# Time mixing: one subtraction for both feature halves, the first token's bonus as bias columns

### Which function is being tuned?

```python
w = -jnp.exp(time_decay)                 # u = time_first, the first token's bonus
def step(carry, kv):
    aa, bb, pp = carry
    kk, vv = kv
    ww = u + kk
    p = jnp.maximum(pp, ww)
    e1 = jnp.exp(pp - p)
    e2 = jnp.exp(ww - p)
    out = (e1 * aa + e2 * vv) / (e1 * bb + e2)
    ww2 = w + pp
    p2 = jnp.maximum(ww2, kk)
    e1b = jnp.exp(ww2 - p2)
    e2b = jnp.exp(kk - p2)
    return ((e1b * aa + e2b * vv, e1b * bb + e2b, p2), out)
```

### What does the change do?

One VectorE subtraction over both feature halves makes h = K - pp, without the bonus; before, two instructions of one half each made h = K + bonus - pp. ScalarE adds what is missing by the bias of each Relu: exp(time_decay) for the state's pair, the bonus for the output's pair. The bias is a column of a feature half, so the output's pair, before two instructions of 128x512, is now four of 128x256. The constants neg_wcol and neg_first replace limit and neg_limit at the start of the layer. The counts of two semaphores follow.

```diff
-        rest, wcol, limit, neg_limit = sb("rest", [P, 3, DC]), sb("wcol", [P, DC]), sb("limit", [P, DC]), sb("neg_limit", [P, DC])
+        rest, wcol, neg_wcol, neg_first = sb("rest", [P, 3, DC]), sb("wcol", [P, DC]), sb("neg_wcol", [P, DC]), sb("neg_first", [P, DC])
...
             def exponents(b):
-                act.wait_ge(h_ready, DC * (b + 1))
+                act.wait_ge(h_ready, b + 1)
                 if b:
                     act.wait_ge(ex_ready, b)
                 for c in range(DC):
-                    nc.scalar.activation(arg[:, 0, 0, c, :], h[b % 2][:, c, :], ACT.Relu, bias=neg_limit[:, c:c + 1]).then_inc(arg_ready, 1)
-                    nc.scalar.activation(arg[:, 0, 1, c, :], h[b % 2][:, c, :], ACT.Relu, bias=limit[:, c:c + 1], scale=-1.0).then_inc(arg_ready, 1)
-                nc.scalar.activation(arg[:, 1, 0], h[b % 2][:], ACT.Relu).then_inc(arg_ready, 1)
-                nc.scalar.activation(arg[:, 1, 1], h[b % 2][:], ACT.Relu, scale=-1.0).then_inc(arg_ready, 1)
+                    nc.scalar.activation(arg[:, 0, 0, c, :], h[b % 2][:, c, :], ACT.Relu, bias=wcol[:, c:c + 1]).then_inc(arg_ready, 1)
+                    nc.scalar.activation(arg[:, 0, 1, c, :], h[b % 2][:, c, :], ACT.Relu, bias=neg_wcol[:, c:c + 1], scale=-1.0).then_inc(arg_ready, 1)
+                    nc.scalar.activation(arg[:, 1, 0, c, :], h[b % 2][:, c, :], ACT.Relu, bias=cols[:, 4, c:c + 1]).then_inc(arg_ready, 1)
+                    nc.scalar.activation(arg[:, 1, 1, c, :], h[b % 2][:, c, :], ACT.Relu, bias=neg_first[:, c:c + 1], scale=-1.0).then_inc(arg_ready, 1)
...
             def maxima(b):
...
                 dve.wait_ge(pp_ready, DC * (b + 1))
-                for c in range(DC):
-                    nc.vector.scalar_tensor_tensor(h[b % 2][:, c, :], K[b % 2][:, c * S:(c + 1) * S], cols[:, 4, c:c + 1], pp[b % 2][:, c, 0:S],
-                                                   ALU.add, ALU.subtract).then_inc(h_ready, 1)
+                nc.vector.tensor_tensor(h[b % 2][:], halves(K[b % 2]), pp[b % 2][:, :, 0:S], ALU.subtract).then_inc(h_ready, 1)
...
-            ch.did(nc.vector.tensor_tensor(limit[:], cols[:, 4, :], wcol[:], ALU.subtract)).see()
-            ch.did(nc.vector.tensor_scalar(neg_limit[:], limit[:], -1.0, None, ALU.mult))
+            ch.did(nc.vector.tensor_scalar(neg_first[:], cols[:, 4, :], -1.0, None, ALU.mult)).see()
+            ch.did(nc.vector.tensor_scalar(neg_wcol[:], wcol[:], -1.0, None, ALU.mult))
```

More of the change, by code:

```diff
@@ L1415, in exponents @@
                 for c in range(DC):
-                    nc.scalar.activation(arg[:, 0, 0, c, :], h[b % 2][:, c, :], ACT.Relu, bias=neg_limit[:, c:c + 1]).then_inc(arg_ready, 1)
-                    nc.scalar.activation(arg[:, 0, 1, c, :], h[b % 2][:, c, :], ACT.Relu, bias=limit[:, c:c + 1], scale=-1.0).then_inc(arg_ready, 1)
-                nc.scalar.activation(arg[:, 1, 0], h[b % 2][:], ACT.Relu).then_inc(arg_ready, 1)
-                nc.scalar.activation(arg[:, 1, 1], h[b % 2][:], ACT.Relu, scale=-1.0).then_inc(arg_ready, 1)
+                    nc.scalar.activation(arg[:, 0, 0, c, :], h[b % 2][:, c, :], ACT.Relu, bias=wcol[:, c:c + 1]).then_inc(arg_ready, 1)
+                    nc.scalar.activation(arg[:, 0, 1, c, :], h[b % 2][:, c, :], ACT.Relu, bias=neg_wcol[:, c:c + 1], scale=-1.0).then_inc(arg_ready, 1)
+                    nc.scalar.activation(arg[:, 1, 0, c, :], h[b % 2][:, c, :], ACT.Relu, bias=cols[:, 4, c:c + 1]).then_inc(arg_ready, 1)
+                    nc.scalar.activation(arg[:, 1, 1, c, :], h[b % 2][:, c, :], ACT.Relu, bias=neg_first[:, c:c + 1], scale=-1.0).then_inc(arg_ready, 1)
             def exponentials(b):
-                act.wait_ge(arg_ready, 6 * (b + 1))
+                act.wait_ge(arg_ready, 4 * DC * (b + 1))
                 if b > 1:
@@ L1486, in keys @@
                 if b > 1:
-                    pe.wait_ge(h_ready, DC * (b - 1))
+                    pe.wait_ge(h_ready, b - 1)
                 project(b, 0, K[b % 2], k_raw)
@@ L1528, in maxima @@
                 if b > 1:
-                    dve.wait_ge(arg_ready, 6 * (b - 1))
+                    dve.wait_ge(arg_ready, 4 * DC * (b - 1))
                 for c in range(DC):
```

### What did one profiled run look like?

How to read it: one execution, slowest core, us unless ns; L and a number is a source line. 1 busy time by engine, 2 the same in 40 slices (tenths; PEclk the granted TensorE clock), 3 DMA queues, 4 the chain that set the end, 5 groups by cost and what they waited for, 6 DMA issues and landing times. The chain is left out here.

```text
span 3246.2 us, 58324 instructions
## 1 busy us (share of the span) xinstructions
PE 2757.6 (85%) x20822; PEld 2106.6 (65%) x20823; DVE 2091.5 (64%) x3807; ACT 1632.5 (50%) x2796; POOL 696.5 (21%) x674
## 2 busy tenths in 40 slices
PE   4999879996857799999869999779999898377899
PEld 2777654443756688888757777645555555265788
DVE  4555548887323331111169999879999999788544
ACT  1333347785222122222246666579999999288000
POOL 0101103444454100000142332032222220000600
PEclk9999989998888899999989999889999999799899
DMA  3000062222745444444321110011111110044554
GB/s 124 1 1 1 3 235 84 80 80 71 254 155 178 146 143 143 143 144 142 121 65 38 40 40 27 1 42 28 27 28 28 27 29 19 28 188 186 194 190 146
DMA packets 132285, 293.65 MB, mean 90 GB/s; under 512 B 20976, under 2 KB 58864, under 8 KB 123376
## 3 DMA queue, kind: packets, MB, share of 16 engines
q1 hardware_dynamic: 105328, 230.04, 21.4%
q0 software_dynamic: 18048, 52.45, 4.9%
q10 hardware_dynamic: 8704, 8.39, 0.7%
HBM read 185.95 MB, written 104.86 MB: 90 GB/s over the span
## 5 line engine op out<-in xcount | busy, mean ns | idle before, releaser
L1234 ACT ACTIVATE cx_h<-bank,c_b 128x256 f32<-128x256 f32 x288 | 121.0, 471 | 410.9 <-PE bank L1189 410.9
L1855 DVE TENSOR_SCALAR e_low<-bank 128x2048 f32<-128x2048 f32 x128 | 293.4, 2292 | 30.4 <-PE bank L1748 30.4
L1189 PE MATMUL bank<-cx_zT,cx_w 128*128 128x256 f32 x1152 | 263.6, 382 | 2.2 <-DMA cx_w<-cw_dram 1.4
L1200 PE MATMUL bank<-c_w,cx_h 128*128 x1152 | 260.4, 379 | 0.0
L1730 ACT ACTIVATE e_low<-e_low 128x2048 f32<-128x2048 f32 x128 | 244.8, 1912 | 4.1
L1728 ACT ACTIVATE e_low<-e_low 128x2048 f32<-128x2048 f32 x128 | 243.6, 1903 | 0.0
L1189 PEld LDWEIGHTS bank<-cx_zT,cx_w 128*128 128x128 f32 x1152 | 220.8, 192 | 33.4 <-DMA cx_w<-cw_dram 1.8
L2207 PE MATMUL bank<-wout,fd_q 128*128 128x256 f32 x1024 | 224.3, 383 | 19.4 <-DVE fd_q L2226 19.4
L1200 PEld LDWEIGHTS bank<-c_w,cx_h 128*128 128x128 f32 x1152 | 213.4, 190 | 26.1
L2207 PEld LDWEIGHTS bank<-wout,fd_q 128*128 128x128 f32 x1024 | 196.6, 192 | 47.0 <-DVE fd_q L2226 19.7
L1748 PE MATMUL bank<-e_qT,e_kT 32*128 32x256 f32 x2048 | 149.3, 405 | 68.3 <-DVE e_high L1856 67.4
(11 more groups left out here) (358 smaller groups left out, 6371.2 us busy)
## 6 DMA issues: line engine op xcount, KB each, us to landing
cx_w<-cw_dram SPq DMA_DIRECT2D x72, 512.0 KB, 3.3
hidden<-fu_h SPq DMA_DIRECT2D x32, 1024.0 KB, 3.9
fd_h<-hidden SPq DMA_DIRECT2D x32, 1024.0 KB, 5.0
cx_rows<-expert_rows SPq DMA_DIRECT2D x72, 256.0 KB, 3.4
slot_y<-cx_y POOLq DMA_DIRECT2D x72, 256.0 KB, 2.6
X<-x_dram SPq DMA_DIRECT2D x4, 2048.0 KB, 18.0
g_cT<-ctxT_dram SPq DMA_DIRECT2D x32, 256.0 KB, 5.1
queries<-g_qT SPq DMA_DIRECT2D x32, 256.0 KB, 5.4
```

The source lines that it names most:

```text
L1189: last = nc.tensor.matmul(H[k][f // 2][:, (f % 2) * GROUP_ROWS:(f % 2 + 1) * GROUP_ROWS], w1[k][:, c, f * P:(f + 1) * P], zT[k][:, c, :], ...
L1200: last = nc.tensor.matmul(Y[k][:, n * D:(n + 1) * D], h[k][:, f, n * P:(n + 1) * P], w2[:, bass.ds(e, 1), f, :].rearrange("p o d -> p (o d ...
L1855: nc.vector.tensor_scalar(flat(low[n % RING][:]), HEADS4.rearrange("p r s -> p (r s)"), -1.0, 0.0, ALU.mult, ALU.max).then_inc(neg_ready, 1)
```

### What were the times without the change?

| what | value |
|---|---|
| profiled execution | 3247.93 us, span 3246.2 us |
| time mixing, stage | about 1640 to 2110 us of the span |
| VectorE busy, 1800 to 1900 us and 1900 to 2000 us | 98.60 and 98.83 of 100 us |
| TensorE matmul busy, the same stretches | 92.48 and 91.88 of 100 us |
| ScalarE busy, the same stretches | 63.97 and 64.30 of 100 us |
| GpSimd busy, the same stretches | 32.24 and 30.12 of 100 us |
| granted TensorE clock, 1700 to 2000 us | 1.00 |
| start of the turn (L1473, TensorE) in two batches on end | 1859.86 and 1873.54 us |
| start of VectorE's L1560 in two batches on end | 1860.42 and 1874.22 us |

### What was predicted before the run?

A two-batch loop through VectorE, TensorE and ScalarE was taken as the limit: (27.36 + 0.56 - 0.19) / 2 = 13.87 us, 0.18 us longer, 5 to 6 us over 28 to 32 batches. Predicted 3260.0 us, between 3251 and 3267 us.

### Faster or slower?

About level: a run takes 0.23% more time than it did.

The changed kernel takes 3262.77 us, the median of 24 runs (3252.96 to 3270.18), against 3254.54 us (24 runs) of the kernel before: ratio 1.0023, 95% interval 1.0016 to 1.003. It is slower by 5 to 10 us. The profiled execution has a span of 3258.9 us.

What follows compares the result with a forecast made beforehand.

Steps and rivals of the forecast that it cites:

- VectorE, busy for 98.8 of 100 us, was not the only limit: Time mixing: a second chain, through TensorE's turn, ScalarE's logarithm and VectorE's gate, is as long as VectorE's work, without slack.
- ScalarE's term, 0.56 us a batch: Ahead of the logarithm: two Relus of 128x512 become four of 128x256, 1.04 us against 1.60 for four, 0.56 us more.
- VectorE's term, -0.19 us a batch: Making h on VectorE: two halves took 0.88 us together, one 128x512 instruction 0.69 us, so about 0.19 us less a batch.
- both enter the loop once in two batches: Loop from sum into X back to the next: spans two batches, 27.36 us; +0.56 and -0.19 are added once, then halved.
- the forecast 0.18 us a batch: Steady period of the time mixing along the loop: becomes 13.87 us, 0.18 us longer.
- The level: Period of the time mixing before the change: taken as 13.68 us a batch, 27.36 us for the loop's two batches.
- The idle time at the gate: VectorE at the gate: expected to stand idle about 0.4 us a batch, waiting for ScalarE's logarithm.
- The rival, hidden slack of 0.5 us in the loop: Two-batch loop: slack lets VectorE's saving through whole, 32 x 0.19 = 6 us, about 3248.5 us; no chance of its own given.
- The forecast of 5.4 us: Whole kernel: 0.18 us a batch over 28 to 32 steady batches, given in the prediction as 5 to 6 us longer.
- the largest chance, 0.52: Whole time within 0.2% of before: chance 0.52; slower by over 0.2% had 0.40, faster by over 0.2% had 0.08.

### Why was the prediction right?

The main cause of the loss of 5 to 10 us: ScalarE's arguments take 0.56 us more a batch, and they lie on a loop over two batches that was already the longest path. VectorE's shorter subtraction gives back only 0.19 us of it. The loop: VectorE's sum of a batch's output into X releases TensorE's turn (the transposes of a later batch), the projections of V and R follow, R releases ScalarE's arguments and exponentials, its logarithm releases VectorE's gate (the instruction that takes the logarithm off R), and VectorE goes on to a later sum. Two batches took 27.49 us before and 27.85 us after, 0.36 us more, which over the steady part accounts for 4.7 us.

- **That VectorE, busy for 98.8 of 100 us, was not the only limit** was right. With ScalarE's part of the change alone (the output pair's two long Relus as four short ones with a bias column, VectorE's instructions as before), two batches took 28.04 us and the kernel was slower by a ratio of 1.0027 (1.0015 to 1.004).
- **ScalarE's term, 0.56 us a batch**, was right: 28.04 - 27.49 = 0.55 us in that run. What the prediction did not see is that the term has two sources. Halving the tiles without a bias operand cost 0.18 us (two batches 27.67 us); the other 0.38 us are the bias operands, some 0.09 us on each of the four Relus, which took 0.49 us with and 0.40 us without. The sum came out whole since it was read from the state's pair, which has bias columns. By the Trainium skill, page "ScalarE: Activation LUTs", section "What ACT_TABLE_LOAD costs", each per-partition pointer operand of an ACTIVATE adds about 93 ns; the trace agrees (493 against 400 ns).
- **VectorE's term, -0.19 us a batch**, was right: with the one subtraction alone (the output's pair kept as two long Relus, which leaves the bonus out) two batches took 27.30 us, 0.19 us less, ratio 0.999 (0.9981 to 0.9998).
- **That both enter the loop once in two batches** was right. The terms add up: 27.49 + 0.55 - 0.19 = 27.85 us, the measured value. Halved, it is the forecast 0.18 us a batch. The level was read a little low (13.68 us, from two starts of the turn, where the gates of the same batches are 13.80 us apart; two batches give 27.49, not 27.36), which made the forecast period 13.87 us instead of 13.93; the difference was untouched by it.
- **The idle time at the gate**, forecast as 0.4 us a batch, came as 0.54 and 0.14 us in turn, 0.34 us in the mean, against nearly nothing before.
- **The rival, hidden slack of 0.5 us in the loop**, did not hold, but the slack can be made: with only the sum into X moved ahead of the ratio in the changed kernel the loop has slack, the period is 13.48 us, and the kernel is faster than before, ratio 0.9985 (0.9976 to 0.9994).

The size fits less well than the mechanism. The forecast of 5.4 us took 28 to 32 batches in the steady state; the traces of both kernels have 26 distances between gates before the last, shorter batches, and 13 pairs of 0.36 us are 4.7 us. The medians of the 24 runs each differ by 8.2 us, and the ratio says 5.2 to 9.8 us. So the forecast lies at the lower end, helped a little by too high a count, and the loop leaves at least 0.5 us unexplained. For the other six kernels the same sum over 26 distances lies inside the interval of the ratio, as 7.2 us in 4.9 to 13.0 us with ScalarE's part alone. The stated range, 3251 to 3267 us, would also have held a time that did not change, so the mechanism rests on the runs and not on the time; the ratio, 1.0023, lies just beyond the 0.2% within which the largest chance, 0.52, was put.

One profiled execution of each kernel does not tell where the rest comes from. The changed kernel's trace is 12.7 us longer, but 9.0 us of this lie ahead of the time mixing, in code that is the same: its first VectorE constant starts at 1624.86 us before and at 1633.83 us after, and between 1622.5 and 1633.8 us in the traces of the eight kernels. The time mixing itself, from there to its last statistics, took 482.2 us before and 485.2 us after, 3.0 us more and not 4.7, mainly since the trace of before has one distance of 15.47 us near its start. TensorE's granted clock was 0.51 there (1693 to 1696 us), the lower of its two levels, after TensorE had been idle for 2.90 us; a group of four matmuls of V took 1.91 us where later ones took 1.03, and the gate behind it waited 1.72 us. The stretch (as in the views of 100 us above) and the timeline:

```profile
1693.00:1696.00 3.00, 3.00 (x10) 2.55 (x10) 3.00 (x6) 1.91 (x4) 0.49 (x1) 0.51 0.26 81
```

```profile
1692.89 0.96 PE L1473 MATMUL bank<-ident,d_z 128*128 128x128 f32 x4 [2.90 <-DVE X L1571]
...
1693.64 1.91 PE L1480 MATMUL bank<-d_zT,d_beforev 128*128 128x256 f32 x4
...
1707.57 1.03 PE L1480 MATMUL bank<-d_zT,d_beforev 128*128 128x256 f32 x4
...
1708.92 0.69 DVE L1560 SCALAR_TENSOR_TENSOR d_gate<-bank,d_whole 128x512 f32<-128x512 f32 x1 [1.72 <-ACT d_whole L1431]
```

The changed kernel's trace has no such batch: there TensorE was idle for 2.71 us at the same place, and the clock stayed at 1.00. How often either kernel has one is not known from one trace each, and the cause of what the loop leaves over stays open.

### What carries over to other kernels?

An engine that is busy for 99% need not set the period: follow who releases whom across batches, sum that loop, and compare it with the engine's own sum. Where both are equal, work moved from one engine to another pays only once the loop has slack. Moving the one instruction that starts the loop can be worth more than the shorter instruction: in the changed kernel it took the period from 13.93 to 13.48 us, where the shorter subtraction saved 0.19 us. What stands between a hand-over and its answer must stay there to cover it. Price a split ScalarE instruction with the operands it will have, since a bias column has a price of its own.

### What did the runs show of the hardware?

- A ScalarE Relu of 128x256 took 0.40 us without and 0.49 us with a bias column, and such instructions followed each other by 0.31 and 0.40 us. Over the four Relus of the output's pair the bias columns cost 0.38 us a batch, two thirds of the 0.56 us.
- In these kernels the loop over two batches showed as alternating periods (13.69 and 13.80 us; 13.72 and 14.13 us), while a period set by one batch's own work was even (13.48 and 13.49 us; 14.45 and 14.45 us).
- Handing 128x512 from VectorE to ScalarE's logarithm and back cost VectorE 0.70 us of idle time a batch where no other work stood between, and none where two row statistics (0.75 us) did.
- TensorE's granted clock fell to 0.51, the lower of its two levels (1693 to 1696 us in the trace of the kernel before), after 2.90 us without a matmul; four matmuls of 128x256 then took 1.91 us together in place of 1.03, and one period grew from 13.80 to 15.47 us. In the changed kernel 2.71 us without a matmul at the same place were followed by a clock of 1.00.
